# Spreading the GpSimd gathers and scatters of a graph-attention softmax evenly over its units

**Trace summary.** The page is one execution under the profiler, slowest core; times in us unless marked ns, Lnnn a source line. Parts: engine busy times, 40 slices in busy tenths (PEclk is TensorE's granted clock), DMA queues, the critical chain, the costliest instruction groups (busy, mean ns, idle before and its releaser), DMA issues. The chain is left out here.

```text
span 2940.8 us, 23949 instructions
## 1 busy us (share of the span) xinstructions
PE 1689.8 (57%) x6027; PEld 1002.0 (34%) x6027; DVE 1793.2 (61%) x2543; ACT 992.6 (34%) x2013; POOL 2157.1 (73%) x2183
## 2 busy tenths in 40 slices
PE   1778777877778777875222232256666554333444
PEld 0444444444444444443111121233333332222222
DVE  2999999999999999996455544422222232222221
ACT  0666666666666666663000000000000001111111
POOL 5677777777777777765777777577777777777773
PEclk9999999999999999999999999966565655555555
DMA  4322111111111111110121121110001112222221
GB/s 146 95 69 69 30 30 30 22 30 30 30 22 30 30 30 22 30 27 4 19 21 21 20 21 21 21 27 13 14 14 13 14 20 75 71 82 79 73 75 49
DMA packets 192260, 113.23 MB, mean 39 GB/s; under 512 B 137789, under 2 KB 169202, under 8 KB 191102
## 3 DMA queue, kind: packets, MB, share of 16 engines
q1 hardware_dynamic: 128374, 91.62, 11.3%
q0 software_dynamic: 63200, 19.82, 6.0%
q10 hardware_dynamic: 552, 0.27, 0.0%
HBM read 72.02 MB, written 39.52 MB: 38 GB/s over the span
## 5 line engine op out<-in xcount | busy, mean ns | idle before, releaser
L544 PE MATMUL p_hb<-rows,wts 16*128 16x512 f32 x392 | 403.0, 1129 | 266.2 <-ACT rows L464 266.2
L403 POOL DMA_INDIRECT x_all<-in_x,src_t x392 | 377.1, 962 | 138.0 <-issue 137.2
L1003 POOL DMA_INDIRECT ag_tab<-ag_all,row_t x392 | 385.8, 984 | 119.5 <-issue 118.0
L990 POOL DMA_INDIRECT stage_all<-a_tab,g_all x392 | 369.8, 943 | 136.4 <-issue 119.2
L762 POOL DMA_INDIRECT g_all<-f_tab,src_t x392 | 375.9, 959 | 119.8 <-issue 119.8
L418 POOL DMA_INDIRECT f_tab<-f_all,row_t x392 | 384.2, 980 | 101.1 <-issue 71.3
L553 PE MATMUL p_wm<-rows,wts 17*128 17x512 f32 x392 | 401.5, 1125 | 13.3 <-DVE e L610 13.3
L549 PE MATMUL p_e<-rows,wts 17*128 17x512 f32 x392 | 402.9, 1129 | 2.0 <-ACT al L480 2.0
L563 PEld LDWEIGHTS p_f<-out_sum,ratio 128*128 128x128 f32 x1568 | 344.1, 332 | 85.0 <-issue 84.0
L563 PE MATMUL p_f<-out_sum,ratio 128*128 128x16 f32 x1568 | 344.7, 370 | 10.1 <-ACT f_all L498 7.3
L427 POOL TENSOR_TENSOR ratio<-n,rec 128x512 f32<-128x512 f32 x196 | 249.0, 1270 | 122.4 <-issue 70.2
(11 more groups left out here) (130 smaller groups left out, 3047.5 us busy)
## 6 DMA issues: line engine op xcount, KB each, us to landing
mask_b<-mask_d SPq DMA_DIRECT2D x49, 512.0 KB, 3.9
ag_tab<-zeros SPq DMA_DIRECT2D x8, 1568.0 KB, 8.0
x_all<-ag_tab SPq DMA_DIRECT2D x24, 512.0 KB, 4.2
f_tab<-none_rows SPq DMA_DIRECT2D x8, 833.0 KB, 8.4
x_all<-f_tab SPq DMA_DIRECT2D x24, 272.0 KB, 3.1
x_all<-in_x,src_t POOLq DMA_INDIRECT x392
f_tab<-f_all,row_t POOLq DMA_INDIRECT x392, 2.1
g_all<-f_tab,src_t POOLq DMA_INDIRECT x392, 2.5
```

Of the source, the lines that this page charges most:

```text
L403: pool.indirect_dma_start(x_all[:, k, :], None, x, bass.IndirectOffsetOnAxis(ap=src_t[:, k:k + 1], axis=0)) \
L544: nc.tensor.matmul(p_hb[:, :], wts[H0:SK, cols], rows[H0:SK, i % 2, q, :], start=True, stop=True).then_inc(hb_ready, 1)
L990: pool.indirect_dma_start(stage_all[:, k, F:LK], None, a_tab, bass.IndirectOffsetOnAxis(ap=g_all[:, k, F:XW].bitcast(i32), axis=0)) \
L1003: pool.indirect_dma_start(ag_tab, bass.IndirectOffsetOnAxis(ap=row_t[:, k:k + 1], axis=0), ag_all[:, k, :], None) \
```

**Starting point.**

- time, median of 3 runs: 2941.05 us (2937.97 to 2945.87)
- profiled execution: time 2943.35 us, span 2940.8 us
- busy in the span: PE, DVE, ACT, POOL: 1689.8, 1793.2, 992.6, 2157.1 us
- 735 to 955 us, a stretch of 220 us in the softmax: PE, DVE, ACT, POOL busy: 175.56, 214.02, 141.20, 170.48 us
- granted TensorE clock in that stretch: 1.00

**Task.**

```python
h = relu(layernorm(x))
w_m = (efeat @ W_msg + b_msg).reshape(E, 16, 16)
w_a = (efeat @ W_attn + b_attn).reshape(E, 16, 16)
h_src = h[src][:, :, None]
e1, e2 = w_m * h_src, w_a * h_src
ex = exp(e2 - segment_max(e2, dst)[dst])
attn = ex / segment_sum(ex, dst)[dst]
x = x + segment_sum(e1 * attn, dst).sum(axis=1)
# then x = x + sage(sage(relu(layernorm(x)))), two mean aggregations over the same edges
```

**Change tried.** Per iteration GpSimd issued 5, 1, 1, 1 gathers and 0, 3, 3, 2 scatters in the units u = 0, 1, 2, 3. Now it issues two of each in every unit. The scatters of iteration i start in the same unit as before (g = 4i + 9, two iterations later at u = 1) and end one unit later (g = 4i + 12). Number, contents and order of the gathers and of the scatters are the same, as is all that the other engines do.

```diff
-                gathers = (range(0, 5), range(5, 6), range(6, 7), range(7, 8))
-                scatters = (range(0, 0), range(0, 3), range(3, 6), range(6, 8))
-                for g in range(NG + 3 * U):
+                gathers = (range(0, 2), range(2, 4), range(4, 6), range(6, 8))
+                scatters = (range(0, 2), range(2, 4), range(4, 6), range(6, 8))
+                for g in range(NG + 2 * U + 2):
                     i, u = g // U, g % U
                     if i + AHEAD < NI:
                         gather(i + AHEAD, gathers[u])
                     if 0 <= g - 3 < NG:
                         ratio_of(g - 3)
-                    if 0 <= i - 2 < NI:
-                        scatter(i - 2, scatters[u])
+                    if 0 <= g - 9 and (g - 9) // U < NI:
+                        scatter((g - 9) // U, scatters[(g - 9) % U])
```

**Estimate beforehand.** The prediction took VectorE to bound the softmax, with GpSimd close behind. 48 x 0.93 = 45 us less and about 1 us more for a last scatter gave 2941 - 44 = 2897 us, range 2889 to 2914.

**Effect.** The kernel now needs 1.2% less time.

The changed kernel takes 2908.06 us, the median of 4 executions (2897.35 to 2910.23), against 2942.25 us before (2937.97 to 2945.87): a ratio of 0.9878, with a 95% interval of 0.9855 to 0.9900. The profiled execution took 2908.44 us, its span is 2905.9 us.

A forecast was written before the change was run, and what follows sets the result against it.

The forecast's parts named there:

- the hold of 1.04 us: Softmax, u = 0: GpSimd's SBUF multiply for the ratio holds VectorE's layer-norm centring about 1.04 us in each of 48 iterations.
- the ScalarE copy: Softmax: the next unit, starting at 814.11, needs this copy, ending at 813.18 behind TensorE's queue; that leaves 0.93 us.
- the full 1.04 us: Softmax, per iteration: the whole hold of the centring; forecast not to come back entirely, only 0.93 us of it.
- its 25.1 us of work: GpSimd's work per softmax iteration, about 25.1 us; the forecast iteration of 25.7 us stays above it.
- not more than 2: Layer norm's square and output: claimed to come later than 2 us into their units, so the ratio runs clear of them.
- 44 was forecast: Whole kernel: 45 us less from the softmax iterations and about 1 us more at its end, 2941 - 44 = 2897 us.
- a gain of 0.93 us from each of 48 iterations: Softmax: the part of the 1.04 us hold that comes back per iteration; 48 x 0.93 = 45 us less.
- 0.11 us was allowed for: Softmax, next unit's start: the part of the 1.04 us hold not coming back because of the ScalarE copy, leaving 0.93 us.
- The 1 us for one more scatter behind the last ratio: End of the softmax: one more scatter is left after the last ratio, adding about 1 us.
- The strongest way to the other side: Softmax: GpSimd falls behind, its ratio slips onto square and output, two holds of 1.04 us; about 2990 us; slower: chance 0.05.

**Why the forecast of 2897 us came out as a gain, and promised about 10 us too much.**

**The main cause is shown.** In the kernel before, GpSimd's multiply for the ratio ran over a small layer-norm operation of VectorE, the centring, which then ended only after the multiply had. VectorE sets the pace of the softmax (busy in 97% of the stretch from 735 to 955 us), so each hold lengthened the iteration until another wait took over: without the hold of 1.04 us an iteration took 25.77 us instead of 26.65, and the wait for a copy on ScalarE took up the other 0.16 us. Moving only the ratio ahead of the five gathers, with all gathers and scatters where they were, gave 2907.44 us against the changed kernel's 2908.06 us and 2943.26 us before (the median of 14 executions that ran beside the experiments): the change helps by when the ratio runs, not by spreading DMA work. How long an operation was held follows the overlap, as one row of each kind shows (centring, square and output are three of the layer norm's small operations):

| kernel | VectorE operation held | us, held (alone) | ends after the multiply by |
|---|---|---|---|
| before | centring | 1.34 (0.28) | 0.16 us |
| gathers of before, scatters new | centring | 1.15 (0.28) | 0.16 us |
| gathers of before, scatters new | square | 0.39 (0.27) | 0.16 us |
| gathers new, scatters of before | output | 0.89 (0.27) | 0.16 us |

In all 173 such overlaps in the traces of these three kernels the operation ended 0.14 to 0.17 us after the multiply.

The held operations read two operands from SBUF (the square reads one tile as both). VectorE's large operations, all with an operand in PSUM, keep their duration under the same multiply: in the changed kernel the multiply at 810.34 covers the start of u = 0, and the two-operand product that starts at 810.61 takes 0.70 us, as the one at 806.67 of before did, which no ratio ran over:

```profile
806.67 0.70 DVE L604 TENSOR_TENSOR p_e<-p_e,hb 128x512 f32<-128x512 f32 x1 [0.75 <-ACT hb L470]
```

The layer norm's sum, small too but with one operand from SBUF, also kept its 0.26 us under the multiply (new gathers, old scatters). That the number of operands in SBUF decides is read from this comparison; no run changes it for one and the same operation. The Trainium skill, SBUF — State Buffer, "Who interferes with whom", states that a VectorE instruction with two SBUF inputs contends with a GpSimd instruction that reads SBUF, that contention over the ports they share is an exclusive lock, and that issue order decides who blocks. The trace agrees on who contends, and, where the multiply starts first, on a full block: the operation ended 0.14 to 0.17 us after the multiply. It does not agree in the kernel before with the ratio of u = 0 cut to 256 columns: there the centring started first, by 0.14 to 0.21 us, and both grew, the multiply to 0.83 to 0.86 us from 0.71 to 0.74, the centring to 0.45 us (median) from 0.28. Nor do the recorded starts tell the outcome: one centring of the kernel before started 0.21 us ahead of its multiply and was held to its end all the same.

**What was forecast rightly.** That the centring was held by the multiply and not by the gathers; that with two gathers per unit the ratio of u = 0 would run well ahead of the centring (it ended 2.2 us before it); that the ScalarE copy would then take over as the limit, so that the full 1.04 us would not come back; and that GpSimd would still keep up, with its 25.1 us of work in an iteration that now takes 25.77 us. One reading was off without harm: the square and the output start 1.8 us after their unit's first multiply, not more than 2 (815.89 and 822.26 before, with those multiplies at 814.11 and 820.47).

**The terms that were mis-sized.** The time fell by 34 us (2942.25 to 2908.06) where 44 was forecast. The forecast's sum took a gain of 0.93 us from each of 48 iterations. Only 43 were held: the median of the centring's line (1320 ns) was taken for all but one of its 49 instances, although the shortest, 281 ns, told that some ran free. The first four and the last two centrings did, and the last two for a reason that stands in the loop (no gathers are left to issue there). Each held iteration gave 0.88 us (26.65 to 25.77), as VectorE's first multiply of u = 1, which waits for the ScalarE copy, starts 0.16 us late where 0.11 us was allowed for. So the softmax became 37.5 us shorter where about 44 was forecast. The 1 us for one more scatter behind the last ratio was right in itself (14 follow it instead of 13), but did not show in the time: from the last centring to the next stage's first instruction it was 82.22 us before and 82.39 us after, because the last ratio itself starts 1.27 us sooner after that centring. Of the 37.5 us, 2.6 were gone at the end of the profiled span, in stages that the change does not touch and that took 1538.7 to 1546.3 us across the six kernels' traces; why they differ, these runs do not show. Executions of the changed kernel alone lie between 2897.35 and 2910.23 us, so a few microseconds there can't be put down to a cause.

**The strongest way to the other side.** The forecast named a GpSimd that falls behind in the short units, so that its ratio slips onto the square and the output, and gave about 2990 us for it. In the changed kernel the ratio stays clear of both (0.27 us each). It is a real danger all the same: with the new gathers and the old scatters, five issues between two ratios made the ratio of u = 2 start 1.24 us into its unit, instead of at its start, the output took 0.89 us, and about two thirds of the gain were lost (2930.6 us).

**What to carry to other kernels.**

When two engines run side by side, look at the small operations of the busy one: if a line's median is several times its shortest, put its start and end beside the other engine's instructions, and see whether it ends a constant time after one of them (here 0.14 to 0.17 us). Then move that instruction, not the work around it: here the order of two statements in GpSimd's loop gave as much as spreading sixteen issues over four units. And count how many instances are really held before multiplying a hold by the number of iterations.

**What the runs showed that was not expected.**

- A hold of the same multiply moves with the schedule: centring, square or output was held in turn, by 1.06, 0.12 and 0.62 us, and each ended about 0.16 us after the multiply.
- Indirect DMA issues of GpSimd did not hold the centring: with the ratio ahead of the gathers it took 0.28 us in the middle of a gather issue of 0.94 us.
- A longer operation on the limiting engine can cost nothing: in the kernel before with only half of the columns of one ratio multiplied, the centring took 0.46 instead of 0.28 us, and the 49 centrings still took 1229.0 us against 1229.4 in the changed kernel, because the ScalarE copy behind TensorE's queue ended no sooner.
